# Narrow diagonal score blocks that share banks, values that come a group late, and maxima one sixth ahead

## Chip, core and metric

The kernel runs on one core of one Trainium2 chip. The metric is the device time of one execution, which covers four batches of one transformer layer. TensorE is called PE here, VectorE DVE, ScalarE ACT, GpSimd POOL, and SyncE, which issues the DMAs, SP. The four computing engines run their own instruction streams and meet only at semaphores.

## What is computed

For each of 4 batches of 1024 tokens with 256 features: a layer norm, an attention with 16 query heads and 4 key heads of 16 features, a residual with a second layer norm, then a gated feed-forward part with ternary weights, and again norm and residual. The change touches the attention:

```python
xq = _apply_rope(q, cos, sin); xk = _apply_rope(k, cos, sin)
xk = jnp.repeat(xk, REPEAT, axis=1)
qk = jnp.einsum('bhtd,bhsd->bhts', xq, xk)
qk = jnp.where(causal[None, None], qk, -jnp.inf)
attn = jax.nn.softmax(qk, axis=-1) * N_EMBED ** (-0.5)
o = jnp.einsum('bhts,bhsd->bhtd', attn, xv)
x = x + _layernorm(_L0_attn_ref(_layernorm(x, axis=-1), ...), axis=-1)
```

## The kernel before

**Head groups.** The 16 heads are taken in four groups of four (`g` from 0 to 3), one group for each key head. Each group has two passes over the scores. The first pass finds the row maxima. It has 36 units (`A_UNITS`): PE multiplies 128 queries with 128 keys for all four heads at once (L499, 512 columns in one bank of `psA`), adds the causal mask in 8 units (L502), and DVE reduces each unit to maxima (L870). Three banks are in turn. After 36 units five small DVE operations ("split", L879 to L887) write the negative maxima beside the queries in `tok`. PE then transposes the queries with their maxima (`turn_queries_max`, L453) and ACT copies them to `qtb` (L708).

**The second pass.** It computes the scores again, now with keys as rows, so that their exponentials are already normalised by the maximum. The 1024 queries are cut in two chunks `c` of 512, the keys in blocks `j` of 128. `QUADS` lists the pairs (c, j): four for chunk 0, eight for chunk 1, 12 in all, each for four heads. Where the key block lies on the diagonal, the first 128, 256 or 384 queries need no score and are skipped, so a diagonal block is 512, 384, 256 or 128 columns wide. A `score` step is one matmul into one of three banks of `psF` (L520) and one exponential by ACT to `probs` (L719). POOL sets the upper triangle of the diagonal blocks to zero (L1071). A `values` step multiplies the four heads' probabilities with the values in fp32 (L543, four column tiles, two instructions each in the trace) and sums them in the fourth bank of `psF`; after the last block of a chunk ACT copies the sum to `oT` (L729). `probs` is a ring of four quads.

**Order.** Every engine walks one list of steps, made by `batch_steps`. Within a group the values of two quads come together, two quads behind the scores (`LAG`). `spread` places extra steps between those of a group by the share of the group's columns that is done: the maxima of the next group over the first 94% (`GROUP_MAXIMA`), so that the passes of two groups overlap; in the second and third group also the statistics and the norm of the next batch's x (L817, L831, into `xn`). The fourth group has no maxima of its own batch to carry: the next batch's projection is placed in its first 45% (`PROJECT_TO`; transposes L436, matmuls L447, rotation on DVE and POOL, then `turn_keys`, L453), then the output stages of the first half of the tokens (`OUT_FROM`), with some early maxima of the next batch. A middle part (the output stages of the other half, with up-projections) and a tail (the feed-forward part with the other maxima) follow. The last batch has no next one, so its fourth group carries output stages alone.

**Waits that matter.** A score waits until the exponential three scores earlier is done (L519); a maxima unit waits until its bank is reduced (L494). PE is strictly in order, so either wait also holds back what stands behind it. `turn_queries_max` waits for the split (L476), and the first score of a group for the copy to `qtb` (L513).

## Time and profile before

| | us |
|---|---|
| median of 3 runs | 917.25 (917.12 to 919.06) |
| profiled execution | 919.46 |
| its span | 917.7 |
| one batch with a next one (from copy of `qtb` to the same copy, 322.63 to 541.84) | 219.2 |
| PE busy | 769.1 (84%) |
| DVE busy | 647.8 (71%) |
| ACT busy | 504.1 (55%) |
| POOL busy | 325.7 (35%) |

A duration of one instruction includes its latency: a 512-column matmul is shown with 0.38 us but the next one starts 0.22 us after it. So in dense stretches the distance of two starts is what an instruction costs. A group of the table below runs from one copy of `qtb` to the next.

### The profile page before, as it was taken

How to read it: one execution, taken by the hardware profiler on the slowest of the kernel's cores; microseconds unless marked ns; L12 is line 12 of the kernel's file. 1: busy time of each engine (PE TensorE's matmuls, PEld its weight loads, DVE VectorE, ACT ScalarE, POOL GpSimd, SP SyncE). 2: the span in 40 equal slices, each digit the busy share in tenths (PEclk: the TensorE clock that was granted, in tenths of full speed). 3: DMA queues.
4: the chain of work that ended last, by engine and by line, in shares of the span. 5: the costliest groups of instructions: out<-in, count | busy, mean ns of one | idle time of the engine just before them, and what ended most of it. 6: DMA issues, size and time to landing. Idle time of an engine off the chain costs nothing.

```text
span 917.7 us, 17106 instructions
## 1 busy us (share of the span) xinstructions
PE 769.1 (84%) x4742; PEld 351.9 (38%) x4742; DVE 647.8 (71%) x1357; ACT 504.1 (55%) x1086; POOL 325.7 (35%) x537
## 2 busy tenths in 40 slices
PE   3669999987796999988788799998779799998775
PEld 2323333443443333344335333344344333323433
DVE  4896789655785888767487678865678678745454
ACT  4417676654343677664342567755444378766351
POOL 4401221624554112163366312153445511113366
PEclk9778999998999999999899999999899999999999
DMA  6130000010003100001000300001000200000001
GB/s 189 35 104 1 2 1 2 1 35 13 0 8 94 43 1 2 1 10 27 13 1 27 116 2 1 1 2 35 10 4 7 85 3 1 1 1 1 1 1 47
DMA packets 19723, 21.32 MB, mean 23 GB/s; under 512 B 2720, under 2 KB 17312, under 8 KB 19616
## 3 DMA queue, kind: packets, MB, share of 16 engines
q1 hardware_dynamic: 19616, 20.06, 7.2%
q8 instruction: 47, 0.77, 0.3%
q14 instruction: 60, 0.49, 0.2%
HBM read 11.67 MB, written 4.19 MB: 17 GB/s over the span
## 4 chain that ended last, share of the span: by engine, by line
PE 51%; issue 14%; DVE 14%; POOL 9%; ACT 8%; ACTq 0%; DVEq 0%; POOLq 0%; DMA 0%; SPq 0%
PE psF L543 13%; PE psA L499 10%; PE psF L520 8%; PE psF L609 7%; DVE pmax L870 6%; ACT probs L719 5%; PE psX L581 2%; POOL rs L1051 2%; POOL rt L1031 2%; PE psA L560 2%; PE psA L502 2%; PE psA L447 2%; POOL outb L1105 1%; DVE z L966 1%; ACT qtb L708 1%
## 5 line engine op out<-in xcount | busy, mean ns | idle before, releaser
L870 DVE TENSOR_REDUCE pmax<-psA 128x4 f32<-128x512 f32 x576 | 362.8, 686 | 95.0 <-PE psA L502 49.1
L719 ACT ACTIVATE probs<-psF 128x512 f32<-128x512 f32 (+3 forms) x768 | 324.7, 500 | 152.3 <-PE psF L520 149.8
L520 PE MATMUL psF<-qtb,kpad 128*128 128x512 bf16 (+3 forms) x768 | 232.5, 337 | 21.3 <-ACT probs L719 8.0
L499 PE MATMUL psA<-kpad,qta 128*128 128x512 bf16 x576 | 223.6, 398 | 24.2 <-DVE pmax L870 18.5
L1071 POOL TENSOR_SCALAR_AFFINE_SELECT probs<-probs 128x512 f32<-128x512 f32 x128 | 82.0, 642 | 328.5 <-ACT probs L719 328.5
L520 PEld LDWEIGHTS psF<-qtb,kpad 128*128 128x128 bf16 x768 | 74.3, 99 | 122.0 <-ACT probs L719 64.4
L543 PE MATMUL psF<-probs,vones 128*32 128x512 f32 (+3 forms) x1152 | 110.3, 493 | 3.0 <-POOL probs L1071 2.3
L499 PEld LDWEIGHTS psA<-kpad,qta 128*128 128x128 bf16 x576 | 55.3, 99 | 144.8 <-DVE pmax L870 102.6
L1029 POOL TENSOR_SCALAR ve<-mv 128x1 f32<-128x1 f32 (+1 forms) x104 | 22.1, 212 | 165.0 <-DVE mv L916 118.6
L1094 POOL TENSOR_TENSOR probs<-gt,probs 128x512 f16<-128x512 f32 x48 | 55.5, 1156 | 27.5 <-ACT probs L764 27.5
L1031 POOL TENSOR_TENSOR rt<-ve,neghalf 128x1 f32<-128x1 f32 (+1 forms) x104 | 61.3, 589 | 8.7
L1051 POOL TENSOR_TENSOR rs<-qk,ropes 128x160 f32<-128x160 f32 x64 | 53.0, 847 | 23.7 <-DVE qk L839 23.7
L609 PE MATMUL psF<-xT,w2T 128*128 128x512 f16 x192 | 51.0, 389 | 6.2 <-DVE gt L951 6.2
L609 PE MATMUL psF<-xT,w1T 128*128 128x512 f16 x192 | 52.7, 400 | 2.3 <-ACT xT L747 2.3
L893 DVE RECIPROCAL rsum<-psA 128x16 f32<-128x16 f32 x32 | 8.1, 255 | 61.8 <-PE psA L560 61.8
L502 PE MATMUL psA<-maskb,identb 128*128 128x512 bf16 x128 | 51.3, 401 | 0.0
L754 ACT ACTIVATE sg<-psF 128x512 f32<-128x512 f32 x48 | 28.6, 596 | 38.6 <-PE psF L609 38.6
L543 PEld LDWEIGHTS psF<-probs,vones 128*32 128x32 f32 x1152 | 28.9, 109 | 53.0 <-issue 31.5
L447 PE MATMUL psA<-wqkv,xnT 128*128 128x384 f32 x128 | 48.7, 504 | 0.3 <-ACT xnT L690 0.3
L951 DVE SCALAR_TENSOR_TENSOR gt<-psF,sg 128x512 f32<-128x512 f32 x48 | 33.0, 688 | 19.0 <-PE psF L609 7.5
L543 PE MATMUL psF<-probs,vlast 128*32 128x512 f32 (+3 forms) x384 | 42.8, 570 | 0.0
L839 DVE TENSOR_TENSOR qk<-psA,bqkv 128x320 f32<-128x320 f32 x32 | 15.7, 492 | 30.1 <-PE psA L447 29.0
(100 smaller groups left out, 882.9 us busy)
## 6 DMA issues: line engine op xcount, KB each, us to landing
x_pre<-in_L_attn_x SPq DMA_DIRECT2D x8, 512.0 KB, 4.5
kpad<-ktall SPq DMA_DIRECT2D x64, 64.0 KB, 2.0
x_res<-in_L_attn_x SPq DMA_DIRECT2D x4, 1024.0 KB, 8.1
out<-outb SPq DMA_DIRECT2D x32, 128.0 KB, 1.7
probs<-in_L_ffn_w SPq DMA_DIRECT2D x2, 640.0 KB, 6.7
probs<-in_L_ffn_w SPq DMA_DIRECT2D x1, 704.0 KB, 9.2
wqkv<-in_L_attn_Wq SPq DMA_DIRECT2D x1, 256.0 KB, 4.6
wo<-in_L_attn_Wo SPq DMA_DIRECT2D x1, 256.0 KB, 7.7
```

The source lines that it names most:

```text
L447: mm = nc.tensor.matmul(psA[:, 1 + t % 2, 0:NQKV], xnT[:, t % 2, k * P:(k + 1) * P], wqkv[:, k, :], start=(k == 0), stop=(k == KT - 1))
L499: mm = nc.tensor.matmul(psA[:, bank, :], qta[:, g % 2, qi * P:(qi + 1) * P], kpad[:, g, :, j * P:(j + 1) * P], start=True, stop=(j < qi))
L502: mm = nc.tensor.matmul(psA[:, bank, :].rearrange("p (h k) -> p h k", h=GH), identb[:], maskb[:].rearrange("p (a k) -> p a k", a=1).to_bro ...
L520: nc.tensor.matmul(psF[:, U % S_BANKS, 0:CH - skip], kpad[:, g, h, j * P:(j + 1) * P], qtb[:, g % 2, c * CH + skip:(c + 1) * CH], start=Tr ...
L543: mm = nc.tensor.matmul(psF[HR * h:HR * h + HR, S_BANKS, skip:CH], v, probs[:, Q % RING, h, 0:CH - skip], start=(j == 0), stop=(j == CB * ...
L609: mm = nc.tensor.matmul(psF[:, bank + k % 2, :], w[:, kt, ht * P:(ht + 1) * P], xT[:, part * KT + kt, cc * CH:(cc + 1) * CH], start=(n == ...
L719: nc.scalar.activation(probs[:, Q % RING, h, 0:n], psF[:, U % S_BANKS, 0:n], ACT.Exp).then_inc(exp_done, 1)
L870: nc.vector.tensor_reduce(pmax[:, qi, :, j], psA[:, max_bank(g, u, banks)[0], :].rearrange("p (h k) -> p h k", h=GH), AX.X, ALU.max).then_ ...
L1031: nc.gpsimd.tensor_tensor(rt[:, cols], ve[:, cols], neghalf[:, cols], ALU.pow).then_inc(rstd_done, 1)
L1051: nc.gpsimd.tensor_tensor(half[:, :, :, e], pair[:, :, :, 1 - e], sin[:, :, :, e].to_broadcast([P, NH + NG, HD // 2]), ALU.mult).then_inc( ...
L1071: nc.gpsimd.affine_select(out=v, in_=v, compare_op=ALU.is_ge, fill=0.0, base=0, pattern=[[0, GH], [1, P]], channel_multiplier=-1).then_inc ...
L1094: nc.gpsimd.tensor_tensor(hT[:, cc, 1, ht, :], gt[:, k % 2, :], hT[:, cc, 0, ht, :], ALU.subtract).then_inc(lo_ready, 1)
```

## The change

The 12 quads become 9 slots of exactly 512 columns. The full blocks keep a slot of their own; (0,1) with (0,3) and (1,5) with (1,7) share one as 384 + 128 columns, (0,2) with (1,6) as 256 + 256. A shared slot has two matmuls into one bank, one exponential of 512 columns, and two triangle operations on POOL. `VALUES` orders the value products so that chunk 0 is finished before chunk 1 begins; the last two of a group (slots 7 and 8) are done within the next group, after its sixth score. The ring has five slots; its room comes from `xn`, which is gone: x is normalised in place, and the next load of x waits for its transposes. Maxima are spread over the three first groups as one stretch: those of the second group over 0 to 0.82 of a group, those of the third over 0.84 to 1.82, those of the fourth over 1.84 to 2.82. The projection of the next batch goes from 10% to 47% of the fourth group, and the output stages begin at 50% instead of 45% (last batch 55% instead of 50%).

```diff
 A_UNITS = [(qi, j) for qi in range(NT) for j in range(qi + 1)]
-QUADS = [(c, j) for c in range(NC) for j in range(CB * (c + 1))]
-NA, NQ = len(A_UNITS), len(QUADS)
-NDIAG = NT
-RING = 4
-LAG = 2
+SLOTS = [[(0, 0)], [(0, 1), (0, 3)], [(0, 2), (1, 6)], [(1, 0)], [(1, 1)], [(1, 2)], [(1, 3)], [(1, 4)],
+         [(1, 5), (1, 7)]]
+VALUES = [[(0, 0)], [(0, 1), (0, 3)], [(0, 2)], [(1, 0), (1, 6)], [(1, 1)], [(1, 2)], [(1, 3)], [(1, 4)],
+          [(1, 5), (1, 7)]]
+VALUES_AT = {3: (0, 1), 4: (2,), 6: (3, 4), 8: (5, 6)}
+VALUES_LATE = {1: (7, 8)}
+NA, NQ = len(A_UNITS), len(SLOTS)
+RING = 5
-GROUP_MAXIMA = (0.0, 0.94)
-PROJECT_TO = 0.45
+GROUP_MAXIMA = ((0.0, 0.82), (0.84, 1.82), (1.84, 2.82))
+PROJECT_FROM, PROJECT_TO = 0.1, 0.47
...
-OUT_FROM = (0.45, 0.5)
+OUT_FROM = (0.5, 0.55)
...
+WHERE = {x: (s, sum(width(*y) for y in blocks[:i])) for s, blocks in enumerate(SLOTS) for i, x in enumerate(blocks)}
+DIAGONAL = {s: [WHERE[x][1] for x in blocks if x[1] >= CB * x[0]] for s, blocks in enumerate(SLOTS)}
+DIAGONAL = {s: places for s, places in DIAGONAL.items() if places}
+NDIAG = sum(len(places) for places in DIAGONAL.values())
+READ = [max(v for v, blocks in enumerate(VALUES) for x in blocks if WHERE[x][0] == s) for s in range(NQ)]
...
+def value_steps(g, which):
+    return [(sum(width(*x) for x in VALUES[v]), ("values", g, v)) for v in which]
 def group_steps(g):
     steps = []
-    for qd in range(NQ + LAG):
+    for s in range(NQ):
         for h in range(GH):
-            if qd < NQ:
-                c, j = QUADS[qd]
-                steps.append((CH - max(0, j - CB * c) * P, ("score", g, qd, h)))
-            if h == 1 and qd % 2 and qd > LAG:
-                width = sum(CH - max(0, j - CB * c) * P for c, j in QUADS[qd - LAG - 1:qd - LAG + 1])
-                steps += [(0, ("values", g, qd - LAG - 1)), (width, ("values", g, qd - LAG))]
-        if qd == NQ // 2 and g + 2 < NG:
+            steps.append((CH, ("score", g, s, h)))
+            if h == 1:
+                steps += value_steps(g, VALUES_AT.get(s, ()))
+                if g > 0:
+                    steps += value_steps(g - 1, VALUES_LATE.get(s, ()))
+        if s == NQ // 2 and g + 2 < NG:
             steps.append((0, ("turn_queries", g + 2)))
-        if qd == NQ - 1 and g + 1 < NG:
+        if s == NQ - 1 and g + 1 < NG:
             steps.append((0, ("turn_queries_max", g + 1)))
+    if g == NG - 1:
+        steps += sum((value_steps(g, which) for which in VALUES_LATE.values()), [])
     return steps
...
     steps = [(0, ("keep_values",))]
-    for g in range(NG - 1):
-        weave = [("max", g + 1, u) for u in range(NA)] + [("split", g + 1)]
-        part = spread(group_steps(g), weave, *GROUP_MAXIMA)
-        if more and g == 1:
-            part = spread(part, STATS, 0.1, 0.9)
-        if more and g == 2:
-            part = spread(part, [("norm_x", t) for t in range(NT)], 0.1, 0.9)
-        steps += part
+    part = sum((group_steps(g) for g in range(NG - 1)), [])
+    for g, (first, last) in enumerate(GROUP_MAXIMA, 1):
+        weave = [("max", g, u) for u in range(NA)] + [("split", g)]
+        part = spread(part, weave, first / (NG - 1), last / (NG - 1))
+    if more:
+        part = spread(part, STATS, 1.1 / (NG - 1), 1.9 / (NG - 1))
+        part = spread(part, [("norm_x", t) for t in range(NT)], 2.1 / (NG - 1), 2.9 / (NG - 1))
+    steps += part
     nexts = [("max_next", 0, u) for u in range(NA)] if more else []
     n_early = int(NA * EARLY_MAXIMA)
     part = group_steps(NG - 1)
     early = staged(range(CB), OUT_STAGES)
     part = spread(part, sum(early, []), OUT_FROM[more], OUT_TO)
     if more:
-        part = spread(part, PROJECT + [("turn_keys",)], 0.0, PROJECT_TO)
+        part = spread(part, PROJECT + [("turn_keys",)], PROJECT_FROM, PROJECT_TO)
         i = [x for _, x in part].index(("turn_keys",))
         part = part[:i + 1] + spread(part[i + 1:], nexts[:n_early], EARLY_FROM, 1.0)
...
-                sp.wait_ge(xn_ready, FROM + b * NT)
+                sp.wait_ge(xnT_mm, FROM + b * NT)
...
+            def score(b, g, s, h):
+                U = (g * NQ + s) * GH + h
+                if s == 0 and h == 0:
                     pe.wait_ge(qtb_ready, b * NG + (g + 1))
                 if U < 2:
                     pe.wait_ge(sig_done, FROM + b * NK)
...
                     pe.wait_ge(gate_done, FROM + b * NK)
                 else:
                     pe.wait_ge(exp_done, b * NG * NQ * GH + (U - S_BANKS + 1))
+                for c, j in SLOTS[s]:
+                    at = WHERE[c, j][1]
+                    mm = nc.tensor.matmul(psF[:, U % S_BANKS, at:at + width(c, j)], kpad[:, g, h, j * P:(j + 1) * P],
+                                          qtb[:, g % 2, c * CH + skipped(c, j):(c + 1) * CH],
+                                          start=True, stop=True)
+                mm.then_inc(s_mm, 1)
+            def values(b, g, v):
+                last = max(WHERE[x][0] for x in VALUES[v])
+                pe.wait_ge(exp_done, b * NG * NQ * GH + (g * NQ + last + 1) * GH)
+                pe.wait_ge(diag_done, b * NG * NDIAG + g * NDIAG + sum(len(DIAGONAL[s]) for s in DIAGONAL if s <= last))
+                if VALUES[v][0] == (0, 0):
+                    if g == 0:
                         pe.wait_ge(gate_done, FROM + b * NK)
                     else:
+                        pe.wait_ge(oT_ready, b * NG * NC + g * NC)
+                    if g == 0:
+                        pe.wait_ge(v_ready, b * NT + NT)
+                    if g == NG - 1:
+                        pe.wait_ge(vlast_ready, b + 1)
+                elif VALUES[v][0] == (1, 0):
+                    pe.wait_ge(oT_ready, b * NG * NC + g * NC + 1)
+                for c, j in VALUES[v]:
+                    s, at = WHERE[c, j]
+                    keys = vlast[:, j, :] if g == NG - 1 else vones[:, j, g, :]
+                    for h in range(GH):
+                        mm = nc.tensor.matmul(psF[HR * h:HR * h + HR, S_BANKS, skipped(c, j):CH], keys,
+                                              probs[:, (g * NQ + s) % RING, h, at:at + width(c, j)],
+                                              start=(j == 0), stop=(c, j) in LAST_BLOCKS)
                 mm.then_inc(pv_done, 1)
...
+            def exp(b, g, s, h):
+                Q = g * NQ + s
                 U = Q * GH + h
                 if h == 0:
+                    before = divmod(Q - RING, NQ)
+                    act.wait_ge(pv_done, FROM + b * NG * NQ + (before[0] * NQ + READ[before[1]] + 1 if Q >= RING else 0))
                 act.wait_ge(s_mm, FROM + b * NG * NQ * GH + (U + 1))
...
-                if t == 0:
-                    dve.wait_ge(xnT_mm, FROM + b * NT)
-                nc.vector.tensor_scalar(xn[:, t, :], x_pre[:, t, :], mv1[:, t, 0:1], rt1[:, t:t + 1],
+                nc.vector.tensor_scalar(x_pre[:, t, :], x_pre[:, t, :], mv1[:, t, 0:1], rt1[:, t:t + 1],
...
+            def diagonal(b, g, s, h):
+                if h < GH - 1 or s not in DIAGONAL:
                     return
+                Q = g * NQ + s
                 pool.wait_ge(exp_done, b * NG * NQ * GH + (Q + 1) * GH)
                 past_waits(pool)
+                for at in DIAGONAL[s]:
+                    v = probs[:, Q % RING, :, at:at + P]
+                    nc.gpsimd.affine_select(out=v, in_=v, compare_op=ALU.is_ge, fill=0.0, base=0,
+                                            pattern=[[0, GH], [1, P]], channel_multiplier=-1).then_inc(diag_done, 1)
```

PE, the boundary of first and second group, before (L520 score, L453 transposes of queries and maxima, L543 values of the last two quads of the first group, L499 and L502 a maxima unit):

```order
L520 MATMUL psF<-qtb,kpad 128x128
L476 ISA
L480 REGISTER_ALU
L453 MATMUL psX<-identb,tok 128x128 x8
L531 REGISTER_ALU
L543 MATMUL psF<-probs,vones 32x256 x4
L529 REGISTER_ALU
L531 REGISTER_ALU
L543 MATMUL psF<-probs,vones 32x128 x4
L519 REGISTER_ALU
L520 MATMUL psF<-qtb,kpad 128x512
```

The same place now (L551 score, L484 the transposes, L530 maxima unit):

```order
L551 MATMUL psF<-qtb,kpad 128x384
L551 MATMUL psF<-qtb,kpad 128x128
L507 ISA
L484 MATMUL psX<-identb,tok 128x128 x8
L548 REGISTER_ALU
L551 MATMUL psF<-qtb,kpad 128x512
L525 REGISTER_ALU
L530 MATMUL psA<-kpad,qta 128x512
```

Two value products that stood between the transposes and the next group's first score have left this place.

PE, a pair of values in the first group before, where eight products stand in one piece:

```order
L520 MATMUL psF<-qtb,kpad 128x384
L494 REGISTER_ALU
L499 MATMUL psA<-kpad,qta 128x512
L543 MATMUL psF<-probs,vones 32x512 x8
L494 REGISTER_ALU
L499 MATMUL psA<-kpad,qta 128x512
```

The pair of slots 5 and 6 now, at the end of that group, with a maxima unit of the third group between them (L576 values, L533 mask):

```order
L530 MATMUL psA<-kpad,qta 128x512
L576 MATMUL psF<-probs,vones 32x512 x4
L525 REGISTER_ALU
L530 MATMUL psA<-kpad,qta 128x512
L533 MATMUL psA<-maskb,identb 128x512
L576 MATMUL psF<-probs,vones 32x512 x4
```

PE, the start of the fourth group of a batch with a next one, before (L436 transposes of x, L447 projection):

```order
L520 MATMUL psF<-qtb,kpad 128x512
L430 ISA
L432 ISA
L436 MATMUL psA<-ident,xn 128x128 x2
L430 REGISTER_ALU
L434 REGISTER_ALU
L436 MATMUL psA<-ident,xn 128x128 x2
L519 REGISTER_ALU
L520 MATMUL psF<-qtb,kpad 128x512
L447 MATMUL psA<-wqkv,xnT 128x384 x2
```

The same start now, from the fifth score on (L467 transposes of x, L478 projection, L576 the late values of the third group):

```order
L551 MATMUL psF<-qtb,kpad 128x128
L461 ISA
L463 ISA
L467 MATMUL psA<-ident,x_pre 128x128 x2
L548 REGISTER_ALU
L551 MATMUL psF<-qtb,kpad 128x384
L551 MATMUL psF<-qtb,kpad 128x128
L461 REGISTER_ALU
L465 REGISTER_ALU
L467 MATMUL psA<-ident,x_pre 128x128 x2
L560 REGISTER_ALU
L576 MATMUL psF<-probs,vones 32x512 x4
```

The first projection stands behind six scores and a value product instead of two scores; four scores stand ahead of this piece, with no maxima among them.

## Rows read from the trace of the kernel before

**Rows 1.** The page: busy time of each engine, and PE's granted clock in 40 slices
```profile
PE 769.1 (84%) x4742; PEld 351.9 (38%) x4742; DVE 647.8 (71%) x1357; ACT 504.1 (55%) x1086; POOL 325.7 (35%) x537
PEclk9778999998999999999899999999899999999999
```

**Rows 2.** Windows: length, busy (x count) by engine as headed, clock, DMA
```profile
core 0: us, PE busy (x) PEld busy (x) DVE busy (x) ACT busy (x) POOL busy (x), PEclk, DMA share, GB/s
322.63:353.81 31.18, 29.97 (x208) 11.27 (x204) 26.60 (x57) 23.08 (x53) 7.59 (x13) 1.00 0.01 2
353.81:384.64 30.83, 29.63 (x200) 10.81 (x196) 26.02 (x49) 21.79 (x51) 5.01 (x9) 1.00 0.01 1
756.59:786.27 29.68, 29.10 (x208) 10.93 (x211) 23.44 (x41) 22.39 (x52) 5.09 (x8) 1.00 0.00 1
786.27:815.61 29.34, 28.77 (x200) 10.48 (x204) 23.44 (x41) 21.48 (x52) 5.10 (x9) 1.00 0.01 1
384.64:410.84 26.20, 22.16 (x144) 12.56 (x137) 14.68 (x32) 16.18 (x36) 16.59 (x22) 0.96 0.01 2
```

**Rows 3.** Waits in the third group: us in total, times, longest
```profile
PEld psA L499 <- DVE pmax L870: 6.7, 17, 0.8
PEld psF L520 <- ACT probs L719: 3.3, 13, 0.5
```

**Rows 4.** Timeline of PE, third group: start us, us, what
```profile
371.27 1.92 PE L543 MATMUL psF<-probs,vones 128*32 128x512 f32 x16
373.13 0.39 PE L499 MATMUL psA<-kpad,qta 128*128 128x512 bf16 x1
373.57 0.38 PE L499 MATMUL psA<-kpad,qta 128*128 128x512 bf16 x1
373.79 0.38 PE L520 MATMUL psF<-qtb,kpad 128*128 128x512 bf16 x1
383.88 0.62 PE L453 MATMUL psX<-identb,tok 128*128 128x128 bf16 x8
384.43 0.64 PE L543 MATMUL psF<-probs,vones 128*32 128x256 f32 x8
```

**Rows 5.** Timeline of PE, start and projection of the fourth group
```profile
385.22 0.42 PE L543 MATMUL psF<-probs,vones 128*32 128x128 f32 x8 [0.15 <-POOL probs L1071]
385.80 0.39 PE L520 MATMUL psF<-qtb,kpad 128*128 128x512 bf16 x1 [0.15 <-ACT qtb L708]
407.84 1.10 PE L453 MATMUL psA<-identb,tok 128*128 128x128 bf16 x16 [2.04 <-DVE tok L860]
```

**Rows 6.** Timeline of ACT, third group
```profile
362.71 3.54 ACT L719 ACTIVATE probs<-psF 128x128 f32<-128x128 f32 x8 [1.96 <-PE psF L520]
373.77 3.86 ACT L719 ACTIVATE probs<-psF 128x512 f32<-128x512 f32 x8 [2.18 <-PE psF L520]
384.64 1.02 ACT L708 ACTIVATE qtb<-psX 128x1024 bf16<-128x1024 bf16 x1 [0.28 <-PE psX L453]
```

**Rows 7.** Timeline of DVE, third and fourth group
```profile
355.93 2.49 DVE L870 TENSOR_REDUCE pmax<-psA 128x4 f32<-128x512 f32 x4 [3.02 <-PE psA L502]
379.62 2.48 DVE L870 TENSOR_REDUCE pmax<-psA 128x4 f32<-128x512 f32 x4 [0.54 <-PE psA L499]
389.23 0.49 DVE L839 TENSOR_TENSOR qk<-psA,bqkv 128x320 f32<-128x320 f32 x1 [5.41 <-PE psA L447]
407.29 0.49 DVE L860 TENSOR_TENSOR tok<-rc,rs 128x320 bf16<-128x320 f32 x1 [0.49 <-POOL rs L1051]
```

**Rows 8.** Groups by line and form: busy us, mean ns
```profile
L1071 POOL TENSOR_SCALAR_AFFINE_SELECT probs<-probs 128x512 f32<-128x512 f32 x128 | 82.0, 642 | 328.5 <-ACT probs L719 328.5
```

**Rows 9.** Windows in the last batch's fourth group
```profile
820.00:822.00 2.00, 1.70 (x7) 0.58 (x6) 0.00 (x0) 2.00 (x8) 0.87 (x2) 0.94 0.00 0
822.00:824.00 2.00, 2.00 (x13) 0.60 (x16) 0.00 (x0) 0.45 (x3) 0.64 (x1) 0.50 0.00 0
```

**Rows 10.** Timeline of PE there
```profile
822.07 3.22 PE L543 MATMUL psF<-probs,vlast 128*32 128x512 f32 x16
```

65 lines of the change are left out of this document (15 added, 50 removed).

## The prediction

> **What bounds the kernel now.** I read the page first, then the windows of single head groups, then the waits inside one group, then the timelines of PE, ACT and DVE there. The page puts PE at 84% of the span, with DVE next, and the granted clock is mostly full [rows 1]. The windows show that no engine is really full in a group: with next-batch statistics or norm beside it (second and third group, three batches) a group takes 31.18 and 30.83 us, with DVE busy 26.60 and 26.02; in the last batch, without that extra DVE work, 29.68 and 29.34 us with DVE at 23.44 [rows 2]. The extra 3 us of DVE cost 1.5 us of time, so DVE's flow matters as well as PE's.
>
> What must PE do in a group? Two starts of 512-column matmuls are 0.22 us apart (373.57, 373.79) [rows 4]; I take 0.217. The 44 matmuls of the maxima are 9.5 us. The scores are 18432 columns for four heads, 36 times 512, so 7.8 us, before and after. The values are 6 pieces; a piece of 8 full products starts at 371.27, and the next matmul at 373.13, 1.86 us for 1024 columns a head. All 4608 columns are 8.4 us by that, and I take 8.8 since the short pieces run worse (0.64 us for 256 columns, 0.42 for 128) [rows 4, 5]. Transposes are 0.6 us a set, one set in the third group and two in the others. The sum is 26.7 us in the third group and 27.3 in the second. So PE loses 3.9 and 4.1 us in these, and 2.4 and 2.6 in the last batch.
>
> Where? First, DVE stands 3.02 us at the start of a group: its first unit waits behind the first score, which waits for the copy to qtb, which waits for the split [rows 6, 7]. It then has 26 us of work in what is left, and PE's loads of maxima units wait 6.7 us for it in total [rows 3] (a load's wait is only partly PE's). Second, at a full piece of values DVE drains its three banks and stands 0.54 us [rows 7]. Third, narrow scores: eight exponentials of 128 columns take 3.54 us, 0.44 each, and eight of 512 take 3.86, 0.48 each [rows 6], so four times the columns cost a tenth more where the 128s are held up by their order. Scores waited 3.3 us for exponentials in that group [rows 3]. Last, at the boundary PE itself loses only 0.15 and 0.15 us, since two value products fill the time of the copy [rows 5].
>
> **The change, part by part.**
>
> *Shared banks.* 48 exponentials a group become 36. PE keeps every matmul. ACT was not full (21.79 of 30.83 us), so its own saving is worth nothing; what counts is that PE no longer waits at narrow scores. A slot of 512 columns needs 0.48 us on ACT, while PE spends 0.22 on its scores, about 0.27 on a maxima unit with its share of masks, and 0.2 on values: 0.7 us, so ACT is covered wherever maxima run. I take a gain of 0.8 us a group. Bounds: 0 (the load waits were hidden) and 3.3.
>
> *Values split and late.* Maxima units now stand between value products of one piece, so DVE's stand of 0.54 us goes, up to five times a group. Where PE bounds (last batch) that gives nothing; where DVE presses, I take 0.4 us. Bounds 0 and 2.7.
>
> *Maxima one sixth ahead.* The split is ready some 0.14 of a group before it is needed, so PE does not wait for it and DVE works on with the next group's units. DVE's stand at the boundary shrinks from 3.02 us, but does not vanish, since the first new unit still stands behind the first score. PE's place is what changes for the worse: from the end of the transposes (383.88 + 0.62) to the next score (385.80) are 1.30 us, which were filled by values [rows 4, 5]. Those values now stand after the sixth score. So PE idles 1.3 us at each boundary instead of 0.3: +1.0 us. If an exponential of 0.48 still stands before the copy on ACT, it is up to 1.8. In exchange the catching up of DVE ends. In second and third group DVE needs 26.6 and 26.0 us plus about 1.5 at the boundary, which is less than PE's 27.3 + 1.3 = 28.6 and 26.7 + 1.3 = 28.0. The two are close, and three banks couple them, so I add 0.5.
>
> *The stretch without maxima.* It is 0.18 of a group at the end of the third one. Six scores stand there in a row. PE would issue them every 0.22 us, ACT takes 0.48, and three banks are ahead: (6 - 3) x 0.26 = 0.8 us lost, in all four batches.
>
> Sum per group: second 27.3 + 1.3 + 0.5 = 29.1 against 31.2; third 26.7 + 1.3 + 0.8 + 0.5 = 29.3 against 30.8. That is 3.6 us a batch, 10.8 in three. Last batch: 27.3 + 1.3 + 0.3 = 28.9 against 29.7, and 26.7 + 1.3 + 0.8 + 0.3 = 29.1 against 29.3, together 1.0. The first groups have no extra work on DVE, but 36 units in 0.82 instead of 0.94 of their length: DVE needs 23.44 us, PE still more, so they gain like the last batch's second, less something for the density: 0.6 each, 2.4 in all. Groups one to three: 14.2 us less.
>
> *Fourth group.* Before, the first projection result reaches DVE at 389.23, 3.4 us after the first score, and the transposes of the keys start at 407.84, 22 us after it [rows 5, 7]. Now six scores (three at once, three at 0.48) and a value product stand ahead of the first projection, about 3.1 us against 1.8, and the scores among the projections are fewer. The length of the phase is that of a chain over DVE and POOL, since PE was busy in 22.16 of 26.20 us [rows 2]; so fewer scores inside do not shorten it much. I take +0.8 us a batch, 2.4 in three. Bounds: -1 (DVE waited for projections now and then) and +5 (all six scores at ACT's rate, a late product, and the time of the last tokens). The output stages start 5% later but still end at 95%, and the last values grow from 384 to 1024 columns in front of the second half's transposes (+1.1 us), while the 896-column piece before them moves ahead of the last narrow scores (-1.6 us at most); I take 0 for these together, bounds -2 and +2 a batch.
>
> *At nothing:* the norm in place (same size, same operation), the wait of the x load for transposes (they were done a tail earlier, and SP has only stores ahead of it), the fifth ring slot. POOL's triangles are still 8 a group at 0.64 us [rows 8]; two in a row behind one slot take 1.3 us, while PE comes to these values six scores later, over 3 us even at ACT's 0.48 with a value piece. If POOL is late there, PE stands.
>
> Total: -14.2 + 2.4 = -11.8 us against the profiled execution's 919.46, so 907.7; that lies 2.2 us over the median, and the same change of the median gives 905.5.
>
> **A rule of the skill against it.** In the last batch's fourth group, which has neither maxima nor projections at its start, PE is busy 1.70 of 2 us at ACT's rate and the clock then goes to 0.50, its level of 1.2 GHz [rows 9]; 896 columns of values take 3.22 us there [rows 10] against 1.92 for 1024 at full clock [rows 4]. The new stretch without maxima, from the end of the third group to the first projections, looks like it. The Trainium skill, "TensorE: Matmul & The Clock Gate", section "A second HAM failure mode: psum-queue depth-cycling", says that small repeated idles between groups of matmuls that cycle through banks can make the clock swing. By that rule the clock would fall here in every batch; by the other groups' rows, all at 1.00, it would not. The new stretch has two value pieces of 1.9 us inside it, which the old one lacked, so I hold the full clock likelier.
>
> **Rivals.**
>
> *The boundary costs more, and the coupling stays.* The copy on ACT stands behind exponentials, which are now full width. If PE stands 2.1 us instead of 1.3 at 12 boundaries, that is 9.4 us of the 11.8, and the result is 915. For it: the last score before it is now 512 columns, not 128. Against it: after the value piece ahead of these scores ACT is idle (it stood 2.18 us at such a place [rows 6]), so it has one exponential left, not three.
>
> *The clock falls at the start of the fourth group.* About 6 us of PE work at half clock in three batches costs 3 us each: 914 to 915.
>
> *The projection chain starts too late: slower.* The place is the first projections of the fourth group, behind scores paced by ACT and late values, with POOL's two triangles of slot 8 before these. DVE, POOL, then transposes, keys, the DMA to kpad and the early maxima all follow it in one chain. From 14.2 / 3 = 4.7 us of delay a batch it eats the whole gain. With 5.5 us the result is 919.5. For it: PE idles already before the transposes (2.04 us [rows 5]), so nothing behind absorbs a delay. Against it: the scores ahead take 2 to 3 us in all.
>
> *More than I count:* if the load waits of rows 3 were all PE's, groups gain another 1 us each: 894.
>
> **How the numbers follow.** Forecast 0.52 (898 to 911, likeliest 905.5), dearer boundary 0.16, clock 0.09, late chain 0.14, more gain 0.09. A measurement of this kernel tells 0.2%, 1.8 us, from no change. The forecast, the larger gain and most of the two middle cases are faster by more than that: 0.80. Within it: 0.08, from the edges of the middle cases and a late chain of some 4.5 us. Slower: 0.12. Leaving a tenth at each side the range is 893 to 918.
>
> **What would show it.** Right: groups one to three of a batch at about 29 us each, ACT's exponentials 576 of 512 columns, DVE's wait at a boundary well under 3 us, and PE's wait for the copy to qtb near 1.3 us, twelve times. Scores' waits for ACT should sit in the third group's end. In the fourth group, the first projection on DVE 4 to 5 us after the first score and the keys' transposes some 23 us after it. Wrong: a granted clock below 1 ahead of the first projection, waits of L576 for POOL of more than 0.3 us, or a batch's fourth group longer by more than 2 us.

## The result, and the profile after

The changed kernel is slower: 933.68 us median (930.78 to 935.46) against 917.18 (916.15 to 919.06) on the same chip, a ratio of 1.0185, 95% interval 1.0155 to 1.0215. Of the profiled executions before had 919.46 us and after 930.78. These 11.3 us can be placed. The other 5 us of the medians' 16.5 lie in which executions were profiled: before's is 2.3 us above its median, the changed kernel's is its fastest, 2.9 us below.

The page after, as in [rows 1], with the exponentials' group:

```profile
PE 755.7 (81%) x4691; PEld 348.0 (37%) x4742; DVE 655.2 (71%) x1357; ACT 483.9 (52%) x894; POOL 322.7 (35%) x537
PEclk9788999988999999989899999998899999999999
L751 ACT ACTIVATE probs<-psF 128x512 f32<-128x512 f32 x576 | 304.6, 615 | 145.4 <-PE psF L551 94.8
```

The exponentials are 576 of 512 columns, so the change does what it says, and ACT has 20 us less to do. PE's share went from 84 to 81%: PE waits more. To see where, I cut each trace at the copies to `qtb`, which part the groups (before: 70.56 us for the first, 815.61 for the last; after: 71.29 and 825.60). The three intervals ahead of each fourth group's copy, over four batches, add up to 404.2 us before and 399.2 after: 5.0 us gained. The intervals from a fourth group's copy to the next batch's first add up to 340.8 and 355.1: 14.3 lost in three batches. Before the first copy 0.7 more, after the last one 1.3 more. Together +11.3, the difference of the spans 917.7 and 929.0.

Windows after, of the second and third group of the second batch (columns as in [rows 2]):

```profile
326.25:357.19 30.94, 28.81 (x203) 11.60 (x206) 27.45 (x59) 21.30 (x41) 7.54 (x13) 1.00 0.01 2
357.19:386.30 29.11, 26.54 (x184) 10.08 (x187) 22.55 (x44) 20.28 (x39) 4.97 (x8) 1.00 0.00 1
```

The third group gained 1.7 us, as forecast; the second 0.2 instead of 2.1. The boundary between them, on PE:

```profile
356.44 0.61 PE L484 MATMUL psX<-identb,tok 128*128 128x128 bf16 x8
358.57 0.38 PE L530 MATMUL psA<-kpad,qta 128*128 128x512 bf16 x1 [1.52 <-ACT qtb L741]
```

PE stands 1.52 us for the copy by this row. One score stands between the transposes and this unit in the order, and its record is missing here. In e6 and e11, two of the experiments below, whose order of steps is the same up to this point, it is recorded, 1.16 us after the copy starts, and the wait is 1.30 us. Now the start of the fourth group, PE:

```profile
387.69 0.59 PE L551 MATMUL psF<-qtb,kpad 128*128 128x512 bf16 x2 [1.73 <-ACT qtb L741]
388.54 1.06 PE L551 MATMUL psF<-qtb,kpad 128*128 128x512 bf16 x3 [0.26 <-ACT probs L751]
390.77 0.69 PE L467 MATMUL psA<-ident,x_pre 128*128 128x128 f32 x2 [0.32 <-ACT xnT L723]
391.39 1.60 PE L576 MATMUL psF<-probs,vones 128*32 128x512 f32 x8
392.92 1.56 PE L478 MATMUL psA<-wqkv,xnT 128*128 128x384 f32 x4
```

DVE there, and the windows with the granted clock behind POOL's column:

```profile
394.61 0.49 DVE L868 TENSOR_TENSOR qk<-psA,bqkv 128x320 f32<-128x320 f32 x1 [11.11 <-PE psA L478]
395.76 0.23 DVE L873 TENSOR_TENSOR vones<-psA,bqkv 128x64 f32<-128x64 f32 x1 [0.66 <-PE psF L576]
```

```profile
386.30:389.30 3.00, 1.26 (x5) 0.51 (x7) 0.00 (x0) 2.45 (x5) 1.22 (x2) 0.97 0.03 5
389.30:392.30 3.00, 2.68 (x16) 1.10 (x14) 0.00 (x0) 2.29 (x6) 1.25 (x2) 0.50 0.01 3
```

Here too the first score's record is missing. e11 has it:

```profile
382.30 0.82 PE L552 MATMUL psF<-qtb,kpad 128*128 128x512 bf16 x3 [1.50 <-ACT qtb L742]
381.14:384.14 3.00, 1.48 (x7) 0.57 (x8) 0.00 (x0) 2.45 (x5) 1.22 (x2) 1.00 0.02 5
600.10:603.10 3.00, 1.49 (x7) 0.57 (x8) 0.00 (x0) 2.45 (x5) 1.22 (x2) 1.00 0.02 5
603.10:606.10 3.00, 2.42 (x16) 0.82 (x14) 0.00 (x0) 2.28 (x6) 1.24 (x2) 0.52 0.01 3
```

In the changed kernel PE has 1.26 us of recorded work in the first 3 us (with the missing score about 1.5), the clock is at 0.50 (its 1.2 GHz level) in the next three, and a values piece of 512 columns a head takes 1.60 us instead of 1.06. The first projection reaches DVE 8.3 us after the copy to `qtb`; before it was 4.6 (389.23 [rows 7] against the copy at 384.64 [rows 6]).

How much of that is the clock can be read from e6 and e11, which have the same steps in the same order here. In four of their six fourth groups with a projection, the second batch of e11 among them, the clock stayed at 1.00, and the first projection still came at 7.5 us. In the changed kernel's three it came at 8.1 to 8.4, and in the third batch of e11, where the half clock lasted longer, at 10.0. So of the 3.8 us some 2.9 are the order of the steps and 0.6 to 0.9 the clock. Most of the 2.9 lies between the first score and the first projection on PE: 4.67 us at full clock in e11 (382.30 to 386.97), 1.84 before.

Third place: the end of the fourth group. First before (third batch, PE), then after:

```profile
656.86 0.61 PE L594 MATMUL psA<-identh,xhl 128*128 128x128 f16 x4 [1.31 <-POOL xhl L1087]
657.39 3.22 PE L543 MATMUL psF<-probs,vlast 128*32 128x512 f32 x16
...
662.51 1.03 PE L609 MATMUL psF<-xT,w1T 128*128 128x512 f16 x4 [0.65 <-ACT xT L747]
663.38 1.03 PE L609 MATMUL psF<-xT,w2T 128*128 128x512 f16 x4
664.34 0.86 PE L543 MATMUL psF<-probs,vlast 128*32 128x256 f32 x16
```

```profile
663.85 0.40 PE L627 MATMUL psA<-identh,xhl 128*128 128x128 f16 x4 [1.43 <-POOL xhl L1116]
664.09 0.38 PE L551 MATMUL psF<-qtb,kpad 128*128 128x384 bf16 x2
666.67 0.60 PE L627 MATMUL psA<-identh,xhl 128*128 128x128 f16 x4 [2.20 <-POOL xhl L1116]
...
669.40 1.88 PE L642 MATMUL psF<-xT,w1T 128*128 128x512 f16 x4 [0.76 <-ACT xT L778]
671.08 1.69 PE L642 MATMUL psF<-xT,w2T 128*128 128x512 f16 x4
672.70 1.06 PE L576 MATMUL psF<-probs,vlast 128*32 128x512 f32 x8
...
674.01 1.07 PE L576 MATMUL psF<-probs,vlast 128*32 128x384 f32 x16
```

`xhl` is a token block after its second norm, split in two f16 parts by ACT and POOL; PE transposes it and ACT copies it to `xT`, which the up-projections (`w1T`, `w2T`) of the feed-forward part read. Before, the pair of first up-projections runs at full clock and 0.86 us of values follow, then the last copy to `oT` that the output stages of the second half wait for. The clock was low before as well (0.50 in both windows from 655 to 661), but what lay in that stretch was the 896-column piece, 3.22 us. After, PE stands for `xhl` and `xT` with nothing beside it, the pair takes 3.3 us, and then come 2.4 us of values with a maxima unit between. From the first up-projection to that copy it was 2.8 us; now it is 5.7. What comes behind the copy has not changed: from it to the next batch's first copy to `qtb` are 51.5 to 52.0 us in every batch of both kernels. For the third batch, counted from the fourth group's copy to `qtb`:

| us after the copy | before | after | difference |
|---|---|---|---|
| first projection result on DVE | 4.6 | 8.4 | +3.8 |
| keys' transposes | 23.2 | 27.1 | +3.9 |
| first up-projection | 58.6 | 61.3 | +2.7 |
| last `oT` copy | 61.4 | 67.1 | +5.7 |
| next batch's first copy to `qtb` | 112.9 | 118.6 | +5.7 |

So there are two losses in this phase: 3.5 to 3.8 at its start, of which 1.5, 1.7 and 2.7 are left at the first up-projection of the three batches, and 3.0 at the group's end (2.9 to 3.0 in each).

### The profile page after: what moved, and what is told of

Its sections match the earlier page's. It is cut to its first block and busy times, and to the rows that moved or that the text cites. A ratio compares the mean times of both kernels' runs of the same rounds, so it can differ in the third digit from the quotient of the medians.

```text
span 929.0 us, 16451 instructions
## 1 busy us (share of the span) xinstructions
PE 755.7 (81%) x4691; PEld 348.0 (37%) x4742; DVE 655.2 (71%) x1357; ACT 483.9 (52%) x894; POOL 322.7 (35%) x537
## 5 line engine op out<-in xcount | busy, mean ns | idle before, releaser
L751 ACT ACTIVATE probs<-psF 128x512 f32<-128x512 f32 x576 | 304.6, 615 | 145.4 <-PE psF L551 94.8
L530 PE MATMUL psA<-kpad,qta 128*128 128x512 bf16 x576 | 224.1, 395 | 42.8 <-DVE pmax L899 16.1
L551 PE MATMUL psF<-qtb,kpad 128*128 128x512 bf16 (+3 forms) x717 | 194.2, 332 | 15.9 <-ACT qtb L741 6.8
L551 PEld LDWEIGHTS psF<-qtb,kpad 128*128 128x128 bf16 x768 | 72.6, 99 | 122.6 <-ACT probs L751 49.3
L576 PE MATMUL psF<-probs,vones 128*32 128x512 f32 (+3 forms) x1152 | 113.2, 499 | 0.0
L530 PEld LDWEIGHTS psA<-kpad,qta 128*128 128x128 bf16 x576 | 56.3, 99 | 145.1 <-DVE pmax L899 99.2
L1060 POOL TENSOR_TENSOR rt<-ve,neghalf 128x1 f32<-128x1 f32 (+1 forms) x104 | 61.3, 589 | 8.7
L1080 POOL TENSOR_TENSOR rs<-qk,ropes 128x160 f32<-128x160 f32 x64 | 50.2, 809 | 24.9 <-DVE qk L868 24.9
L533 PE MATMUL psA<-maskb,identb 128*128 128x512 bf16 x128 | 51.3, 401 | 0.0
L478 PE MATMUL psA<-wqkv,xnT 128*128 128x384 f32 x128 | 49.4, 510 | 0.3 <-ACT xnT L723 0.3
L576 PEld LDWEIGHTS psF<-probs,vones 128*32 128x32 f32 x1152 | 28.2, 109 | 53.2 <-issue 44.0
L868 DVE TENSOR_TENSOR qk<-psA,bqkv 128x320 f32<-128x320 f32 x32 | 15.7, 492 | 42.8 <-PE psA L478 40.7
L759 ACT ACTIVATE oT<-psF 128x512 f32<-128x512 f32 x32 | 19.3, 602 | 41.2 <-PE psF L576 41.1
```

The costliest lines, as they stand in the source:

```text
L478: mm = nc.tensor.matmul(psA[:, 1 + t % 2, 0:NQKV], xnT[:, t % 2, k * P:(k + 1) * P], wqkv[:, k, :], start=(k == 0), stop=(k == KT - 1))
L530: mm = nc.tensor.matmul(psA[:, bank, :], qta[:, g % 2, qi * P:(qi + 1) * P], kpad[:, g, :, j * P:(j + 1) * P], start=True, stop=(j < qi))
L533: mm = nc.tensor.matmul(psA[:, bank, :].rearrange("p (h k) -> p h k", h=GH), identb[:], maskb[:].rearrange("p (a k) -> p a k", a=1).to_bro ...
L551: mm = nc.tensor.matmul(psF[:, U % S_BANKS, at:at + width(c, j)], kpad[:, g, h, j * P:(j + 1) * P], qtb[:, g % 2, c * CH + skipped(c, j):( ...
L576: mm = nc.tensor.matmul(psF[HR * h:HR * h + HR, S_BANKS, skipped(c, j):CH], keys, probs[:, (g * NQ + s) % RING, h, at:at + width(c, j)], s ...
L751: nc.scalar.activation(probs[:, Q % RING, h, :], psF[:, U % S_BANKS, :], ACT.Exp).then_inc(exp_done, 1)
```

## The experiments

All are timed against the kernel before on the same chip (915.32, 915.95 and 915.39 us in the three sets, and 917.18 beside the changed kernel, so ratios compare better across sets than microseconds). "Groups" and "rest" are the two sums above: 12 intervals, and 3 (all from the profiled run of each). Batches of one trace differ in the rest by up to 3 us (118.5, 118.4 and 121.0 in e3; 114.2, 113.5 and 116.2 in e9), so small differences there say nothing.

| kernel | us | ratio (95%) | groups | rest |
|---|---|---|---|---|
| before | 915.3 to 917.2 | 1 | 404.2 | 340.8 |
| changed | 933.68 | 1.0185 (1.0155 to 1.0215) | 399.2 | 355.1 |
| e1 projections from 3% | 931.25 | 1.0168 (1.0122 to 1.0213) | 398.6 | 355.7 |
| e2 maxima at old shares | 945.55 | 1.0326 (1.0246 to 1.0406) | 412.2 | 356.1 |
| e3 values home | 926.88 | 1.0121 (1.0079 to 1.0162) | 390.7 | 357.9 |
| e4 shared banks alone | 959.74 | 1.0476 (1.0433 to 1.0518) | 429.2 | 354.3 |
| e5 home, old projection shares | 919.98 | 1.0047 (1.0028 to 1.0066) | 390.1 | 351.9 |
| e6 changed, values 5 and 6 behind | 937.11 | 1.0223 (1.0189 to 1.0258) | 398.6 | 359.1 |
| e7 before, maxima ahead | 917.95 | 1.0031 (1.0006 to 1.0056) | 406.4 | 340.1 |
| e8 = e5 with values 5 and 6 behind | 926.36 | 1.0118 (1.0084 to 1.0152) | 389.0 | 359.4 |
| e9 = e5, up pair behind the values | 910.49 | 0.9944 (0.9925 to 0.9963) | 390.5 | 343.9 |
| e10 = e9, values 7 earlier | 920.77 | 1.0041 (1.0024 to 1.0058) | 389.8 | 352.5 |
| e11 = changed, up pair behind | 923.74 | 1.0088 (1.0059 to 1.0117) | 397.3 | 349.6 |
| e12 = before, up pair behind | 914.34 | 0.9989 (0.9970 to 1.0008) | 401.2 | 339.1 |

### e1 to e4: which part of the change costs

```diff
 e1  -PROJECT_FROM, PROJECT_TO = 0.1, 0.47
     +PROJECT_FROM, PROJECT_TO = 0.03, 0.47
```

> Only the start of the next batch's projection moves, from 10% to 3% of the fourth group (its end stays at 47%); everything else is the changed kernel (933.7 us, 929.0 in its profiled span). In the changed kernel's trace the first projection result reaches DVE 8.3 us after the copy of qtb (394.61 against 386.30) where it was 4.6 us before (389.23 against 384.64), and the time from that copy to the next batch's first copy is 118.1 instead of 114.2 us, three times. Theory A, the projection chain starts too late and its delay is paid in full: the first projection stands behind two scores instead of six and a value product, comes 2 to 3 us earlier, and each of three batches gets that back, 6 to 9 us, so 925 to 928. Theory B, the loss is the clock, which is 0.50 from 389.3 to 392.3: PE gets dense work earlier, so the clock may stay up, again 2 to 3 us a batch, but then the windows at the start of the fourth group show 1.00; if they still show 0.50 and time falls, it was the start. Theory C, the shared 512-column banks themselves cost (wider exponentials in front of ACT's copies): no change, 933 to 934.

Little came back: 2.4 us of medians, 1.6 by the ratios, and nothing of the rest (+0.6). That is none of the three theories' times. The clock was still at 0.53 behind the start of the third batch's fourth group (609.30 to 612.30). DVE in the third batch shows why the earlier start did not help:

```profile
613.07 0.49 DVE L868 TENSOR_TENSOR qk<-psA,bqkv 128x320 f32<-128x320 f32 x1 [9.52 <-PE psA L478]
617.41 0.22 DVE L873 TENSOR_TENSOR vones<-psA,bqkv 128x64 f32<-128x64 f32 x1 [3.85 <-PE psF L576]
```

The projection is earlier, but its write to `vones` must wait for the third group's late values, which still read it. So while the values are late they hold the chain, whatever its share.

```diff
 e2  -GROUP_MAXIMA = ((0.0, 0.82), (0.84, 1.82), (1.84, 2.82))
     +GROUP_MAXIMA = ((0.0, 0.94), (1.0, 1.94), (2.0, 2.94))
```

> Only the maxima go back to the first 94% of each group (0 to 0.94, 1 to 1.94, 2 to 2.94); shared banks, late values and the projection from 10% stay. In the changed kernel three groups with their start take 103.4 us a batch against 105.0 before. Theory A (late chain) says the maxima's place gave the groups what little they gained: DVE again stands at each boundary, the copy of qtb waits for the split, and now no values fill this wait; about 1.5 us a boundary of the nine with DVE work after them, so 940 to 948. Theory D, the stretch of six scores without maxima at the third group's end and the density of the first group are what costs: the time falls to 929 or less, and the clock stays at 1.00 at the start of the fourth group, since maxima run up to its start.

```diff
 e3  -VALUES_LATE = {1: (7, 8)}
     +VALUES_LATE = {}
     +VALUES_END = (7, 8)
 @@ group_steps(g), after the last slot
     +    steps += value_steps(g, VALUES_END)
```

> Only the last two value products (slots 7 and 8) come home: they stand in their own group right behind the transposes of queries and maxima, ahead of the next group's first score, instead of within the next group. Maxima one sixth ahead, shared banks, projection from 10% stay. Theory A: PE's idle time of 1.3 to 1.7 us at the boundary (1.51 and 1.73 us waited for the copy of qtb) is filled by 1.9 us of values, and in the fourth group the first projection no longer stands behind a value product: 12 boundaries by 1.3 us, less where the second product waits for POOL's two triangles (up to 0.6 each), and 1 us in three fourth groups. That is 10 to 15 us, so 919 to 924. Theory C (the shared banks cost): the boundary gain shows in PE's wait, but the fourth group stays at its length, 927 or more. A rival to both: the exponentials and two triangles of slot 8 end so late that PE waits for them as long as it did for the copy: 932 to 936.

e4 undoes all three (e2, e3, and the shares of projection and output at 0.0 to 0.45 and 0.45 / 0.5).

> Three of the four parts are undone together: the last values of a group stand at its end, the maxima run over the first 94% of each group, projection and output stages have their old shares (0 to 45%, from 45 and 50%). Left are nine shared 512-column slots, the order of the values, the ring of five and the norm in place. Theory A: it is at or below the kernel before, 912 to 918, since only PE's waits at narrow scores change (0.8 us a group at most). Theory C: the wide exponentials and the pair of triangles cost by themselves, and it stays at 925 or more. Between them, 918 to 925, the last value pair (1024 columns behind exponentials of full width, where it was 384 columns) would be the reason, seen as waits of the values for POOL at the boundary.

e2 came as its theory A has it: 945.55, with the groups 13.1 us longer, so with late values the maxima ahead are worth 12 to 13 us. In e3 the groups fall by another 8.5 us to 390.7: the second group takes 29.7 us and the third 28.4. The late values were not a gain but a loss of 1.2 and 0.7 us a group. The time, 926.88, lies between theory A's 919 to 924 and theory C's 927, since nothing came back in the rest. e4 missed theory A by 42 us, and theory C, 925 or more, gives no reason for so much. It shows what the maxima ahead are for. PE and DVE at the start of its third group:

```profile
367.01 0.64 PE L484 MATMUL psX<-identb,tok 128*128 128x128 bf16 x8 [2.63 <-DVE tok L916]
367.58 3.54 PE L576 MATMUL psF<-probs,vones 128*32 128x512 f32 x24
```

```profile
371.81 2.49 DVE L899 TENSOR_REDUCE pmax<-psA 128x4 f32<-128x512 f32 x4 [4.93 <-PE psA L533]
```

PE stands 2.63 us for the split, then does 3.54 us of values while DVE stands 4.93. Before, narrow scores and two values products (382.01, 1.71 us) lay between the last maxima unit and the transposes, and PE did not wait there. In e4 that pair of values stands ahead of the last unit, and two full-width scores are all that is left behind it. The clock has a part in the 40 us too: it was 0.94 over this group (367.80 to 402.86), and 1.00 over the same group in e5.

### e5 and e7: early chain with values home; maxima ahead without sharing

e5 is e3 with the projection's and output's old shares. e7 is the kernel before with the changed kernel's maxima in one stretch.

> Two parts undone: a group's values all within it, and the fourth group's projections and output steps at their old shares; shared banks and maxima ahead stay. Theory 1 (the fourth group of the changed kernel loses time because the projection chain starts late and TensorE is starved, at half clock, before it; with the last values at home an early start is no longer held by them): keys' transposes come back from 27 us to about 24 us after the copy of qtb, and the time falls by 2 to 3 us a batch against 926.9 (values home alone), to 918 to 921. Theory 2 (the start of the chain is hidden; what the fourth group loses is at its end): keys' transposes earlier by 2 to 3 us, the last oT copy as late as before, time within 2 us of 926.9.

> The kernel before with one part of the change alone: maxima and splits as one stretch, done at 0.82, 1.82 and 2.82 of a group. Theory 1 (the third group's 1.7 us, 30.8 to 29.1, came from the maxima being ahead, and would come without shared banks): groups of 30.5, 30 and 29.5 us, fourth group unchanged, 912 to 915. Theory 2 (the denser maxima make VectorE and not the score slots the bound, and only the shared banks made room for them): groups one and two longer by 0.5 to 1 us, the third shorter by 1, time 916 to 919.

e5: theory 1, 6.9 us less than e3. The keys' transposes are at 24.9 us after the copy (e3 26.2, changed kernel 27.1), the first projection on DVE at 6.2 (7.9, 8.3). The rest is 6.0 us shorter; 2.6 of that is one long batch of e3 (121.0), and the 3.4 left are about the keys' 1.3 in three batches. The output stages' share moved in the same edit, and no run separates the two. The boundary in e5, PE:

```profile
350.35 0.61 PE L484 MATMUL psX<-identb,tok 128*128 128x128 bf16 x8
350.89 1.07 PE L576 MATMUL psF<-probs,vones 128*32 128x512 f32 x8
...
352.43 1.07 PE L576 MATMUL psF<-probs,vones 128*32 128x384 f32 x16
```

The wait of 1.30 us in the changed kernel is filled with 2.1 us of values. e7: theory 2 in the total (+2.0 us, which is at the limit of what can be told), but not in its place: second and third group fell to 30.8 and 29.3, the first rose from 43.0 to 45.3. Set against e5 (42.8, 29.7, 28.4), sharing with its new order of values is worth 1.1 and 0.9 us in the second and third group and 2.5 in the first, once the maxima are ahead.

### e6 and e8: fill the waits for xhl with two values steps

```diff
 -            if h == 1:
 +            if h == (GH - 1 if (g, s) == (NG - 1, NQ - 1) else 1):
                  steps += value_steps(g, VALUES_AT.get(s, ()))
 +            if h == 1:
```

> One step moved in the changed kernel: of the fourth group alone, values steps 5 and 6 stand behind the group's last score instead of two scores ahead of it. Theory A (the end of the fourth group: the changed kernel has no TensorE work left to put beside the waits for xhl, stands 1.4 and 2.2 us, and the first up-projections run at the lower clock, 1.88 and 1.69 us instead of 1.03): the two up-projections take 1.03 to 1.3 us, the last oT copy comes 1.5 to 3 us earlier after the copy of qtb (67.1 us now), time 922 to 927. Theory B (it is the number of columns between the last score and the last oT copy that counts: 1024 here instead of 384): with 1,920 columns behind the last score the copy comes 0 to 2 us later, time 933 to 939.

> As the kernel with values home and the old shares, and of the fourth group values steps 5 and 6 (with 7 and 8 behind them) stand behind the last score. Theory A (the end of the fourth group, starved TensorE at the lower clock beside the waits for xhl): 1.5 to 3 us a batch less than that kernel. Theory B (columns behind the last score): 0 to 2 us a batch more. If both the late chain and the end of the group are what the change lost, this one is at 911 to 916, below the kernel before.

Theory A fell: +3.4 us in e6, +6.4 in e8 over e5. Counted from the fourth group's copy to `qtb`, the last `oT` copy of the four batches is at 66.7, 67.0, 67.1 and 44.1 us in the changed kernel and at 69.0, 66.5, 67.5 and 47.0 in e6, together +5.1; from e5 to e8 it goes from 64.8, 66.1, 66.1 and 44.9 to 66.2, 68.4, 68.8 and 45.1, together +6.6. That is theory B's direction and about its size. Windows of e6 in the second batch show why filling the waits gave nothing:

```profile
442.30:445.30 3.00, 0.39 (x1) 0.10 (x1) 2.85 (x8) 2.36 (x5) 2.09 (x5) 0.95 0.27 70
445.30:448.30 3.00, 2.48 (x13) 0.56 (x13) 1.94 (x5) 1.01 (x2) 2.73 (x6) 0.50 0.09 23
```

The two steps were filler where they stood. Taken away, PE works 0.39 of 3 us there (0.61 in the changed kernel's emptiest three), the clock is at 0.50 afterwards, and in their new place they take 1.9 us each instead of 1.06, ahead of the last `xhl` transposes and so of the pair and of the last values. In this batch the pair then found the full clock and nothing was lost; in the first it did not (1.88 and 1.91 us), and the copy came 2.3 us later.

### e9, e11, e12: the up-projection pair behind the values

```diff
 -    i = max(order.index(x) for x in (("score", NG - 1, NQ - 1, GH - 1), ("turn_x1", CB - 1))) + 1
 +    i = max(order.index(x) for x in (("score", NG - 1, NQ - 1, GH - 1), ("turn_x1", CB - 1),
 +                                     ("values", NG - 1, NQ - 1))) + 1
```

> As the kernel with values home and the old shares (919.98 us), and in each batch the first up-projection pair stands behind the fourth group's last values steps instead of ahead of them. There TensorE waits 0.76 us for xT, does the pair in 1.88 and 1.69 us at the lower clock, and only then the values that the last oT copy waits for. Theory A (that pair is on the path to the copy, and the values could fill the waits): the copy comes 2 to 4 us earlier after the copy of qtb (66.1 now), 1.5 to 3 us a batch arrive at the end, time 908 to 914, below the kernel before. Theory B (the path after the group is set by the pair itself, the values only move the wait): the pair starts 3 us later, time 918 to 922.

> The changed kernel with this one move alone: the first up-projection pair behind the fourth group's last values. Theory A: 1.5 to 3 us a batch less than the changed kernel's 933.68, 921 to 928. Theory B: within 2 us of 933.7.

> The kernel before with the same move alone. There the pair runs at the full clock, 1.03 us each, and the values behind it are 0.86 us, so both theories expect little: the oT copy up to 1.5 us earlier, 911 to 917 under A, 915 to 920 under B. If it falls by as much as the others, the place of the pair is a gain of its own that has nothing to do with shared banks.

PE in e9, second batch:

```profile
431.20 0.40 PE L628 MATMUL psA<-identh,xhl 128*128 128x128 f16 x4 [2.20 <-POOL xhl L1117]
...
432.88 1.94 PE L577 MATMUL psF<-probs,vlast 128*32 128x512 f32 x8
434.75 0.61 PE L531 MATMUL psA<-kpad,qta 128*128 128x512 bf16 x1
435.29 1.50 PE L577 MATMUL psF<-probs,vlast 128*32 128x384 f32 x16
436.72 1.04 PE L643 MATMUL psF<-xT,w1T 128*128 128x512 f16 x4
437.59 1.03 PE L643 MATMUL psF<-xT,w2T 128*128 128x512 f16 x4
```

Theory A, three times: 910.49, 923.74 and 914.34 lie in its ranges (e12 says little, since its two ranges overlap and its time differs little from before's). The values need no `xT`, so they start at once, take the half-clock stretch and its end, and the pair runs at the full clock beside the `oT` copy. That copy is at 61.3, 61.3, 64.0 and 41.5 us in the four batches (e5: 64.8, 66.1, 66.1 and 44.9). In the changed kernel the move alone is worth 9.9 us by the medians and 8.9 by the ratios, in e5 9.5 and 9.4, in the kernel before 1.1, with an interval that includes no change. So the place of the pair is not much of a gain of its own: it became a cost of 2.2 to 2.5 us a batch when shared banks left 1024 columns of values behind it, instead of 384, and took the 896-column filler from the wait ahead of it. e9 is faster than both kernels, by 4.9 us than the one before. Against e12, the kernel before with the same move, it gains 3.9, which is what shared banks and maxima ahead are worth together once nothing is lost to their places.

### e10: the seventh values step two scores earlier

```diff
 +            if (g, s, h) == (NG - 1, NQ - 1, 2):
 +                steps += value_steps(g, VALUES_END[:1])
 -    steps += value_steps(g, VALUES_END)
 +    steps += value_steps(g, VALUES_END[g == NG - 1:])
```

> As the kernel with the pair behind the values, and of the fourth group values step 7 stands two scores earlier, beside the wait of 2.20 us for xhl. Theory A (empty waits for xhl and the lower clock after them are what the end of the group costs): another 0.5 to 1.5 us a batch less, 904 to 911. Theory B (the xhl chain on the other engines paces this stretch and TensorE's work beside it is free either way): within 2 us of the kernel with the pair behind.

Both theories missed: +10.3 us. PE, then POOL:

```profile
437.85 0.61 PE L630 MATMUL psA<-identh,xhl 128*128 128x128 f16 x4 [2.19 <-POOL xhl L1119]
438.38 1.94 PE L579 MATMUL psF<-probs,vlast 128*32 128x512 f32 x8
...
441.08 0.63 PE L554 MATMUL psF<-qtb,kpad 128*128 128x384 bf16 x2
...
443.86 1.94 PE L579 MATMUL psF<-probs,vlast 128*32 128x384 f32 x16 [1.72 <-POOL probs L1103]
```

```profile
442.58 1.23 POOL L1103 TENSOR_SCALAR_AFFINE_SELECT probs<-probs 128x512 f32<-128x512 f32 x2 [3.44 <-ACT probs L754]
```

PE runs in order, so the step did not fall into the wait but behind it, ahead of the last score. In e9 that score comes 0.23 us after the transposes of `xhl`, here 3.23 (441.08 - 437.85), of which 1.9 are the moved step at half clock and the rest a maxima unit and the next transposes. Its exponential and POOL's two triangles (1.23 us) follow, and the last values wait 1.72 us for them.

## Why the prediction was wrong, point by point

**Shared banks, 0.8 us a group: about right, but only with the maxima ahead.** e5 against e7 gives 1.1 and 0.9. With the maxima at their old shares, in e4, groups get longer (32.8 and 34.9 in the third batch against 31.2 and 30.8). The prediction never asked what the narrow scores and the pair of values at a group's end were hiding.

**Values split and late, 0.4 us gained: wrong in sign.** The runs show a loss of 1.2 and 0.7 us a group (changed kernel against e3). The boundary's idle time was forecast at 1.3 us, and where the first score is recorded (e6 and e11) it is 1.1 to 1.3, and 1.4 to 1.5 ahead of the fourth group. So this size was right, and the dearer-boundary rival (2.1 us) did not come. The error was to take on the idle time at all, where the values at home fill it because the split is already early. Splitting the pieces without making them late was not run, so that part of the 0.4 us stays open.

**Groups one to three, 14.2 us: 5.0.** The third group came as forecast (29.3, measured 29.11), the second did not (29.1, measured 30.94). With the values home they take 28.4 and 29.7, so the late values are what the second group's gain went to. The first groups' 0.6 each did not come (43.0 and 43.4 us before in the second and third batch, 43.3 and 43.2 after), and of the last batch's 1.0 there is 0.1 (29.7 and 29.3, now 30.4 and 28.5).

**Start of the fourth group, +0.8 us a batch: mis-sized.** It is +3.8 at the first projection, inside the bound of +5 that I gave, and all of it reaches the keys' transposes. Two rivals held at once there, of unequal size: the late chain with 2.9 us and the fall of the clock to 0.50 with 0.6 to 0.9, where the rival had priced it at 3. The forecast had 3.1 us against 1.8 from the first score to the first projection; it is 4.67 against 1.84 at full clock (e11). The sum had only scores and a value product in it, and not the second transposes' wait for the copy to `xnT`, which ACT does behind the exponentials (0.86 us in e11). It also left out the half clock, and `vones` waiting for the late values (0.66 us, in e1 3.85).

The clock did fall here, to 0.50 in all three batches of the changed kernel, which I had held the less likely. My reason against it was two values pieces of 1.9 us inside the stretch. The first is there, ahead of the boundary (383.05, 1.92 us). The second is one product, 1.06 us at full clock, and it comes only after the fall; between them PE waits for the copy. The Trainium skill, "TensorE: Matmul & The Clock Gate", section "A second HAM failure mode: psum-queue depth-cycling", says that small idles between groups of matmuls can make the clock swing. The trace agrees in that the clock swings where scores stand in a row, but it does not show that the small idles did it: a wait of 1.5 us for the copy stands there beside those of 0.26 and 0.32 us between scores.

**End of the fourth group, taken at nothing, bounds -2 to +2: the step that failed most.** The `oT` copy comes 3.0 us later behind the first up-projection, in each of the three batches. I added up columns (+1.1, -1.6) and so gave the 896-column piece a price when it was a cover: before, it stood in the wait for `xhl`. And I did not list what else stood ahead of the last values, the up-projection pair. Putting the pair behind takes off 8.9 to 9.9 us by itself, more than half of the 16.5. Not all of that is the loss of this step, since the same move takes 1.1 off the kernel before: it also hides the pair beside the copy.

**The sign.** The groups gained 5.0 and the rest lost 14.3 in three batches, 4.8 us each. The late-chain rival decided "from 4.7 us a batch" against a gain of 14.2; with a gain of 5.0 it would have decided from 1.7. My 0.12 for slower rested on a gain that had itself not been doubted enough.

**Open:** e9's rest is still 3.1 us longer than before's. Its first two batches (114.2 and 113.5) are as long as before's (114.2 and 113.8), though the first projection is 1.6 us later (6.2 against 4.6); the third, with the same steps, has 116.2. There the granted clock was 0.50 for 10.2 us (617.1 to 627.3), in the second batch for 3.4 (402.1 to 405.5). Why equal batches get half clocks of unequal length was not found. The spans of e9 and before differ by 10.4 us, the medians by 4.9; the verdicts go by the medians. Before's profiled execution (919.46 us, clock 0.946) is longer than each of the 44 others timed beside the experiments (912.84 to 919.28), and in the first set its runs at a clock of 0.946 took 919.1 us and the one at 0.956 took 913.0.

## What to carry to other kernels

When a step is moved, ask first what it was covering: list, for each wait near its old place, what engine time is left beside it, and price the wait as bare if nothing is. On an engine that runs in order, work that needs nothing goes ahead of work that waits for something, but only if no third step that feeds another engine stands behind it (e9 against e10). Making pieces bigger saves an engine that isn't the bound little and takes away the small fillers at the boundaries, so it goes together with making the boundary's own chain early (e4 against e5, which differ in the maxima's place alone: 40 us).

## What the runs showed of the chip

PE's granted clock was at 0.50 (1.2 GHz) right behind stretches in which PE had little work: 1.26 us of 3 at the fourth group's start in the changed kernel, 0.39 of 3 in e6, 0.61 of 3 at the end of the changed kernel's fourth group. Little work did not always bring it down: in e11 the second and third batch did 1.48 and 1.49 us of 3 at this start, in the same steps, and the clock stayed at 1.00 behind the one and was at 0.52 behind the other. The difference in time was 2.5 us at the first projection (7.5 and 10.0). A wait can so be paid twice, once by itself and once by what stands behind it, and which step that is can be chosen: in the kernel before and in e9 it is a piece of values, in the changed kernel it is the pair, with the last 1024 columns of values still to come.
